# A tower kernel of interleaved transform, row gather and low-rank product: three pieces of work moved within its step

## The chip, the cores and the metric

The kernel runs on one core of one Trainium2 chip. The metric is the device time of one execution in microseconds; the time given for a kernel is the median of several runs. The profile is of one execution of its own, with its own time.

## The reference

`x` holds 64 channels of 128 rows with 64 complex weights each. Three layers follow one another; the first makes rows of 1024 from the weights, the other two work on those rows.

```python
h = tok(log_dt, Lambda, x, 1024)          # K = Re(sum_n Wc[n] * exp(dt*Lambda[n] * position))
h = h + attn(layernorm(h))
    # attn: corr = irfft(rfft(x) * conj(rfft(x))); weights, delay = top_k(corr, int(log(1024)) = 6)
    #       sum over the 6 of softmax(weights) * x[(index + delay) % 1024]
h = h + ffn(layernorm(h), W_org, lora_down, lora_up, lora_keys, Wq)
    # ffn:  x @ W_org.T + sum_e coef_e * (x @ down_e) @ up_e
    #       coef = softmax(keys @ (Wq @ mean of x over its 128 rows) / sqrt(128))
```

The output is 64 channels x 128 rows x 1024 in float32. The kernel holds a channel as one tile of 128 partitions x 1024.

## The kernel before, in words

Three phases run one after another: `tables` (constants and weight scales), `generate` (the first layer; its rows go to `k_rows` in DRAM) and `tower` (the other two layers). The change lies in `tower`, which takes most of the span.

`tower` is a software pipeline over the 64 channels. In step i (in the code 2r+u) each engine works on several channels at once, named by an offset: `has(r, u, 3)` guards the work on channel i+3, and `upto(engine, name, r, u, off)` waits until the semaphore `name` has counted channel i+off. Steps -3 to 1 are written out, 2 to 59 come from a loop of two steps, the rest are written out again. There is no scheduler: each engine works through its own list in the order in which `step` is written for it, so a wait holds back everything behind it on that engine.

The way of one channel through the steps:

- offset 4 and 3: SyncE (SP) loads the row tile `kt`. ScalarE (ACT) makes its statistics and the normalised `xn`. VectorE (DVE) and GpSimd (POOL) fold `xn` into `fo`. ACT writes `fh[:, 0]`, the float16 high half of `fo`. DVE writes `fh[:, 1]`, the low half (L1018), and counts `fold_lo`. SP waits for it and transposes both halves with one DMA into `foT` (L753), whose end counts `fold_turned`. SP also stores `kt` twice over into `k_twice` (L762), from which the gathers read.
- offset 2: TensorE (PE) waits for `fold_turned` and runs `forward` (L1132, 24 matmuls). ACT squares the result into `sq`, DVE adds to the power `pw` (L1014), PE transposes `pw` (4 transposes, L1146), ACT and DVE split it into `pT`, and PE runs `backward` (L1140, 12 matmuls). DVE adds up the correlation `cb`, takes its maxima and writes the `lag` indices, which count `vals_ready`. From them POOL issues five indirect DMAs, the gathers of 128 shifted rows (L831). ACT and DVE make the softmax weights `wfac` and count `wf_ready`. ACT writes `part_sum` from the loaded tile `kb` (L939, `acc0_done`), after which SP loads the next `kb` (L767).
- offset 1: DVE adds the five gathered tiles `gb` to `part_sum` one by one (`gather_sum`, L972); the fifth writes `x2` (L976) and also waits until the output stored from that buffer two channels earlier is out. Statistics, the normalised `x2n` on ACT (L917), then PE transposes it (8 transposes, `t3_done`); ACT and DVE split the result into the halves of `xT` (L930, L1089), and DVE makes the scores `sc` (L1096).
- offset 0: PE turns `sc` into `mean` (L1159), and runs the down product (L1108, 24 matmuls), the base product (`base`, L1115, 8 chunks of 6 matmuls) and the up product (`lora_up`, L1123, 4 chunks of 6 matmuls), with the transposes of `hs` between. DVE adds `acc` into `x2` (L984) one step later and SP stores it (L748).

PE's list of one step is: mean, down product, `forward`, base chunks 0 and 1, transposes of `pw`, transposes of `hs`, base chunks 2 and 3, `backward`, base chunks 4 to 7, up chunks before `ROW_AT`, the 8 transposes of `x2n`, the remaining up chunks. The constant stands at the end of PE's program:

```python
TURN_AT, BACK_AT, ROW_AT = 2, 4, 2
```

Of the kernel before, what the change touches and what calls it, by code (L numbers as in the profile page):

```python
# [11 lines left out]
ALU = mybir.AluOpType  # L12
# [578 lines left out]
def tower(nc, v):  # L591
# [8 lines left out]
    with ExitStack() as ctx:  # L600
        def sb(name, shape, dt=F32):
            return ctx.enter_context(nc.sbuf_tensor(name, shape, dt))

        def sem(name):
            return ctx.enter_context(nc.semaphore(name))
# [8 lines left out]
        fo = sb("fo", [P, 4, Q])  # L614
        fh = sb("fh", [P, 2, 4 * Q], F16)
        foT = sb("foT", [P, 2, 8, P], F16)
# [63 lines left out]
        S = {n: sem(n) for n in names}  # L680
# [16 lines left out]
        def at(r, u, i):  # L697

            return isinstance(r, int) and 2 * r + u == i

        def has(r, u, off):

            return not isinstance(r, int) or 0 <= 2 * r + u + off < NT

        def upto(eng, name, r, u, off, per=1, short=0):

            sm = S[name]
            if isinstance(r, int):
                if 2 * r + u + off >= 0:
                    eng.wait_ge(sm, per * (2 * r + u + off + 1) - short)  # L710
            else:
                eng.wait_ge(sm, r * (2 * per) + per * (u + off + 1) - short)
# [10 lines left out]
        source_ready = sem("source_ready")  # L723

        @block.sync
        def _(sp):
            def number(r, mult, add):
                return mult * r + add if isinstance(r, int) else sp.snap(r * mult + add)

            def step(r, u):  # L730
                t4, t3, tm = ((u + o) % 2 for o in (4, 3, -1))
                row4, row3, rowm = (number(r, 2 * H, (u + o) * H) for o in (4, 3, -1))
                xn_need = number(r, 2, u + 3)
                out_need = number(r, 2, u)
                dbl_need = number(r, 32, 32 * ((u + 2) // 2 + 1))
                gone_need = number(r, 2, u + 2)
                init_need = number(r, 2, u + 3)

                fold_need = number(r, 2, u + 4)
                if has(r, u, 4):  # L740

                    if not isinstance(r, int) or 2 * r + u + 2 >= 0:
                        sp.wait_ge(S["xn_ready"], xn_need)
                        sp.wait_ge(doubled[t4], dbl_need)
                    sp.dma_start(kt[:, t4], k_rows[bass.ds(row4, H), :]).then_inc(k_loaded[t4], 16)
                if has(r, u, -1):
                    sp.wait_ge(S["out_ready"], out_need)
                    sp.dma_start(out_rows[bass.ds(rowm, H), :], x2[:, tm]).then_inc(out_stored[tm], 16)  # L748
                if has(r, u, 3):

                    sp.wait_ge(S["fold_lo"], fold_need)
                    sp.sem_inc(source_ready, 1)
                    sp.dma_start(foT[:, :, :, :].rearrange("p a c h -> p (a c) h"),  # L753
                                 fh[:, :, :].rearrange("p a f -> p (a f)"), transpose=True).then_inc(S["fold_turned"], 16)
                if has(r, u, 3):

                    for copy in range(2):
                        if has(r, u, 1):
                            sp.wait_ge(S["x2_ready"], gone_need)
                        else:  # L760
                            sp.wait_ge(k_loaded[t3], 16 * ((2 * r + u + 3) // 2 + 1))
                        sp.dma_start(copies[t3][copy], kt[:, t3]).then_inc(doubled[t3], 16)  # L762
                if has(r, u, 3):

                    if has(r, u, 2):
                        sp.wait_ge(S["acc0_done"], init_need)
                    sp.dma_start(kb[:, :], k_rows[bass.ds(row3, H), :]).then_inc(base_loaded[t3], 16)  # L767


            sp.dma_start(kt[:, 0], k_rows[0:H, :]).then_inc(k_loaded[0], 16)  # L770

            sp.dma_start(down_st, down.rearrange("(c p) o -> p c o", p=P)).then_inc(down_loaded, 16)
            sp.dma_start(half[:, :, :], w_chunks[:, WH:IC]).then_inc(half_loaded, 16)
            step(-2, 1)
            sp.dma_start(up_st[:, :, :], up.rearrange("(c p) o -> p c o", p=P)).then_inc(up_loaded, 16)
            steps(sp, step, FIRST + 1)
            for u in range(2):
                sp.wait_ge(out_stored[u], 16 * NT // 2)
                sp.wait_ge(doubled[u], 32 * NT // 2)
# [164 lines left out]
        def _(dve):  # L944
            V = nc.vector

            def ts(out, in0, a, b=None, op0=ALU.mult, op1=ALU.bypass):
                return V.tensor_scalar(out, in0, a, b, op0, op1)
# [30 lines left out]
            def step(r, u):  # L979
# [25 lines left out]
                    ts(coef[:, :], ex8[:, :], soft[:, 3:4]).then_inc(S["coef_ready"], 1)  # L1005
                if has(r, u, 1):
                    upto(dve, "acc0_done", r, u, 1)
                    for s in range(0, 4):
                        gather_sum(r, u, s)
                if has(r, u, 2):  # L1010

# [1 line left out]
                    upto(dve, "sq_done", r, u, 2)  # L1013
                    V.tensor_tensor(pw[:, :], sq[:, 0], sq[:, 1], ALU.add).then_inc(S["p_ready"], 1)  # L1014
                    V.tensor_copy(nk[:, :], n1[:, u % 2]).then_inc(S["kept1"], 1)
                if has(r, u, 3):
                    upto(dve, "fold_hi", r, u, 3)
                    V.tensor_tensor(fh[:, 1], fo[:, :, :].rearrange("p a b -> p (a b)"), fh[:, 0], ALU.subtract)\  # L1018
                        .then_inc(S["fold_lo"], 1)
                if has(r, u, 2):  # L1020
                    upto(dve, "pT_hi", r, u, 2)
                    V.tensor_tensor(pT[:, 1].rearrange("p c h -> p (c h)"), tr[:, 0],
# [37 lines left out]
                if has(r, u, 2):  # L1060

                    t = u % 2
                    upto(dve, "wexp_done", r, u, 2)
                    stt(wsum[:, 1:2], e4[:, 0:1], wsum[:, 0:1], e4[:, 1:2], ALU.add, ALU.add)
                    dve.drain()
                    V.reciprocal(rsum[:, 0:1], wsum[:, 1:2])
                    dve.drain()
                    V.tensor_tensor(rsum[:, 1:2], rsum[:, 0:1], nk[:, 0:1], ALU.mult)
                    dve.drain()
                    ts(wf[:, t, 0:3], e4[:, 0:3], rsum[:, 1:2])  # L1070
                    ts(wf[:, t, 3:4], e4[:, 3:4], rsum[:, 1:2], 1.0, ALU.mult, ALU.add)
                    V.tensor_copy(wf[:, t, 4:5], nk[:, 1:2])
                    dve.drain().then_inc(S["wf_ready"], 1)
                if at(r, u, -3):

                    dve.wait_ge(down_hi, 1)
                    stt(d16[:, 1], down_st, scale[:, 1:2], d16[:, 0], ALU.mult, ALU.subtract).then_inc(down_lo, 1)
# [22 lines left out]
        def _(pe):  # L1100
# [51 lines left out]
            def step(r, u):  # L1152
# [43 lines left out]
                    transposes(tr_flat, x2n[:, :], 8).then_inc(S["t3_done"], 1)  # L1196
                if has(r, u, 0):
                    lora_up(range(ROW_AT, RC)).then_inc(S["acc_done"], 1)
            TURN_AT, BACK_AT, ROW_AT = 2, 4, 2
            steps(pe, step)  # L1200


# [26 lines left out]
```

## Time and profile before

| | |
|---|---|
| median of 3 runs | 2183.85 us (2181.75 to 2183.93) |
| the profiled execution | 2181.88 us, span 2180.1 us |
| PE busy | 1877.9 us, 86% of the span |
| DVE busy | 1678.8 us, 77% |
| ACT busy | 1149.3 us, 53% |
| POOL busy | 622.1 us, 29% |
| DMA queue of SP | 260.29 MB, 36.6% of 16 engines' span |
| DMA queue of POOL (the gathers) | 167.79 MB, 24.1% |

The span is the time from the first to the last instruction of the profiled execution; 1.8 us of its time lie around it. A busy share is an average over three phases with different limits. From about 370 us to about 2110 us the profile repeats itself with a period of about 28.5 us, one step of `tower`, with the granted TensorE clock at 1.00, and the change is read from one such period. "Idle before" is the time an engine stood still before an instruction, with the one that released it.

### The profile page before, as it was taken

What the parts mean: (1) busy time and instruction counts of PE and PEld (TensorE: products, weight loads), DVE (VectorE), ACT (ScalarE), POOL (GpSimd) and SP (SyncE); (2) the same over time, 40 slices, a digit from 0 to 9 for tenths busy, and PEclk for the clock granted to TensorE, in tenths of its full rate; (3) what the DMA queues carried; (4) which work ended last, traced back from release to release, by engine and by line L of the source; (5) the groups of instructions that cost most, each with busy time, mean ns of one, the idle gap of its engine ahead of it and who ended that gap; (6) DMA issues with size and microseconds to landing.
All of it is one profiled execution on the core that took longest, in us unless ns stands there. A gap on an engine that the chain in (4) does not pass through costs nothing.

```text
span 2180.1 us, 33425 instructions
## 1 busy us (share of the span) xinstructions
PE 1877.9 (86%) x10132; PEld 1064.8 (49%) x10132; DVE 1678.8 (77%) x3392; ACT 1149.3 (53%) x3291; POOL 622.1 (29%) x787
## 2 busy tenths in 40 slices
PE   0477624999999999999999999999999999999998
PEld 0355412555555555555555555555555555555554
DVE  8999738777777777877777777778777777777773
ACT  6799854455544544544555445445545554454432
POOL 3000033333333233333333332333333333333320
PEclk9988856999999999999999999999999999999999
DMA  5377775666666565666566665656666666665642
GB/s 216 88 221 229 213 240 160 202 200 210 211 197 195 191 205 197 209 212 199 198 209 212 197 196 191 203 199 207 212 201 197 208 212 198 195 196 199 200 158 78
DMA packets 253192, 428.37 MB, mean 196 GB/s; under 512 B 145392, under 2 KB 145776, under 8 KB 253040
## 3 DMA queue, kind: packets, MB, share of 16 engines
q1 hardware_dynamic: 207088, 260.29, 36.6%
q0 software_dynamic: 46080, 167.79, 24.1%
q8 instruction: 11, 0.18, 0.0%
q14 instruction: 13, 0.11, 0.0%
HBM read 260.25 MB, written 134.22 MB: 181 GB/s over the span
## 4 chain that ended last, share of the span: by engine, by line
PE 33%; DVE 28%; issue 13%; ACT 7%; DVEq 6%; DMA 1%; ACTq 0%; SPq 0%
PE acc L1115 23%; DVE part_sum L972 14%; ACT xT L930 6%; PE fe L1140 4%; DVE evn L994 4%; PE tr L1146 3%; DVE fo L999 2%; DVE xT L1089 2%; DVEq L996 2%; DVE pw L1014 2%; DVE x L984 2%; DVEq L990 2%; PE acc L1123 1%; PE hps L1108 1%; DVEq L1004 1%
## 5 line engine op out<-in xcount | busy, mean ns | idle before, releaser
L1115 PE MATMUL acc<-w,xT 128*128 128x512 f16 x3072 | 694.0, 379 | 0.0
L1115 PEld LDWEIGHTS acc<-w,xT 128*128 128x128 f16 x3072 | 300.4, 98 | 321.9
L831 POOL DMA_INDIRECT gb<-k_twice,lag x320 | 307.0, 959 | 187.0 <-DVEq L1059 107.9
L1123 PE MATMUL acc<-u,hT 128*128 128x512 f16 x1536 | 352.2, 379 | 0.0
L1108 PE MATMUL hps<-d,xT 128*128 128x512 f16 x1536 | 343.5, 380 | 0.0
L972 DVE SCALAR_TENSOR_TENSOR part_sum<-gb,wfac,part_sum 128x1024 f32<-128x1024 f32 x256 | 328.6, 1283 | 14.4
L817 POOL TENSOR_TENSOR n<-c,mhalf 128x1 f32<-128x1 f32 x64 | 36.6, 572 | 843.8 <-DVEq L962 843.8
L1089 DVE TENSOR_TENSOR xT<-tr,xT 128x512 f16<-128x512 f32 x128 | 88.5, 692 | 235.7 <-ACT xT L930 235.7
L930 ACT ACTIVATE xT<-tr 128x128 f16<-128x128 f32 x512 | 133.6, 293 | 212.1 <-issue 201.5
L1108 PEld LDWEIGHTS hps<-d,xT 128*128 128x128 f16 x1536 | 151.3, 101 | 167.7 <-issue 2.4
L1123 PEld LDWEIGHTS acc<-u,hT 128*128 128x128 f16 x1536 | 150.2, 98 | 167.1
L1132 PE MATMUL fe<-fwd,foT 128*128 128x256 f16 x1536 | 180.0, 274 | 32.5 <-DMA foT<-fh 31.2
L583 PE MATMUL ps_k<-wav,wp 128*128 128x256 f32 x512 | 135.6, 431 | 69.9 <-DVE wp L567 69.9
L1132 PEld LDWEIGHTS fe<-fwd,foT 128*128 128x128 f16 x1536 | 151.0, 98 | 64.9 <-issue 31.6
L872 ACT ACTIVATE fh<-fo 128x1024 f16<-128x1024 f32 x64 | 67.7, 1057 | 197.5 <-DVE fo L1000 197.5
L583 PEld LDWEIGHTS ps_k<-wav,wp 128*128 128x128 f32 x512 | 110.8, 219 | 94.4 <-ACT kst L523 41.5
L899 ACT ACTIVATE osb<-fe 128x257 f32<-128x257 f32 x64 | 24.8, 387 | 209.6 <-PE fe L1140 209.6
L532 ACT ACTIVATE pr<-wb,s2b 128x64 f32<-128x64 f32 x512 | 123.8, 335 | 15.0 <-DVE s2b L549 15.0
L890 ACT ACTIVATE pT<-tr 128x512 f16<-128x512 f32 x64 | 38.2, 597 | 177.3 <-PE tr L1146 177.3
L879 ACT ACTIVATE hs<-hps,coef 128x64 f32<-128x64 f32 x512 | 111.0, 326 | 13.6 <-PE hps L1108 13.5
L930 ACT ACTIVATION_READ_ACCUMULATOR xT<-tr 128x1 f32 x512 | 114.7, 224 | 0.0
L807 POOL TENSOR_TENSOR odd<-xn 128x511 f32<-128x511 f32 x64 | 86.2, 1346 | 88.9 <-ACT xn L861 88.9
(191 smaller groups left out, 2787.2 us busy)
## 6 DMA issues: line engine op xcount, KB each, us to landing
k_twice<-kt SPq DMA_DIRECT2D x128, 512.0 KB, 3.7
k_rows<-kst SPq DMA_DIRECT2D x64, 512.0 KB, 6.2
kt<-k_rows SPq DMA_DIRECT2D x64, 512.0 KB, 7.8
kb<-k_rows SPq DMA_DIRECT2D x64, 512.0 KB, 7.4
out<-x SPq DMA_DIRECT2D x64, 512.0 KB, 8.3
gb<-k_twice,lag POOLq DMA_INDIRECT x320, 6.5
wa<-in_w_re SPq DMA_DIRECT2D x16, 256.0 KB, 2.8
wb<-in_w_im SPq DMA_DIRECT2D x16, 256.0 KB, 3.0
```

Of the source, the lines that this page charges most:

```text
L532: last = nc.scalar.activation(pr[:, u, j, k], wb[:, u, j], ACT.Copy, scale=s2b[:, u, j, k:k + 1])
L583: last = nc.tensor.matmul(ps[:, j, q * PART:(q + 1) * PART], wp[:, u, j, 2 * q:2 * q + 2].rearrange("p a c -> p (a c)"), wav[:, u, j], sta ...
L831: G.indirect_dma_start(gb[:, s], None, twice[u % 2], bass.IndirectOffsetOnAxis(ap=lag[:, s:s + 1], axis=0)).then_inc(gathered[s], 16)
L879: last = A(hs[:, e * R:(e + 1) * R], hps[:, e * R:(e + 1) * R], ACT.Copy, scale=coef[:, e:e + 1])
L930: last = A(xT[:, t, 0, c], tr[:, b, (c % 4) * P:(c % 4 + 1) * P], ACT.Copy, accum_out=xsum[:, c:c + 1])
L972: stt(part_sum[:, :], gb[:, s], weight, part_sum[:, :], ALU.mult, ALU.add)
L994: V.tensor_tensor(evn[:, 1:HALF], xn[:, 1:HALF], xn[:, L - 1:HALF:-1], ALU.add)
L1089: V.tensor_tensor(xT[:, t, 1, 4 * b:4 * b + 4].rearrange("p c h -> p (c h)"), tr[:, b], xT[:, t, 0, 4 * b:4 * b + 4].rearrange("p c h -> p ...
L1108: m = mm(hps[:, :], x[:, a, c], d16[:, b, c], start=first, stop=last)
L1115: m = mm(acc[:, o], x[:, a, c], w16[:, b, c, o * 512:(o + 1) * 512], start=c == 0 and (a, b) == (0, 0), stop=False, skip_group_check=True)
L1123: m = mm(acc[:, o], hT[:, a, c], u16[:, b, c, o * 512:(o + 1) * 512], start=False, stop=c == RC - 1 and a == 1, skip_group_check=True)
L1132: m = mm(fe[:, part // 2, (part % 2) * Q:(part % 2 + 1) * Q], foT[:, a, 2 * part + c], fwd[:, b, 2 * part + c], start=c == 0 and (a, b) == ...
```

## The change

It moves three things and adds or removes no computation.

1. PE: `ROW_AT` goes from 2 to 1. The 8 transposes of `x2n` stand behind one up chunk, and three chunks follow.
2. DVE: of the five gathered sums, the fourth (`s` = 3) moves from ahead of the power `pw` to behind it and the small copy `nk`.
3. DVE and SP: the low half of the fold, `fh[:, 1]`, moves from behind `pw` to behind the softmax weights `wf_ready`, and ahead of the `xT` halves. On SP the transposing DMA, which waits for it, moves from ahead of the two `k_twice` stores to behind them, ahead of the `kb` load.

```diff
@@ sync: step @@
                 if has(r, u, 3):
 
-                    sp.wait_ge(S["fold_lo"], fold_need)
-                    sp.sem_inc(source_ready, 1)
-                    sp.dma_start(foT[:, :, :, :].rearrange("p a c h -> p (a c) h"),
-                                 fh[:, :, :].rearrange("p a f -> p (a f)"), transpose=True).then_inc(S["fold_turned"], 16)
-                if has(r, u, 3):
-
                     for copy in range(2):
...
                         sp.dma_start(copies[t3][copy], kt[:, t3]).then_inc(doubled[t3], 16)
+                if has(r, u, 3):
+
+                    sp.wait_ge(S["fold_lo"], fold_need)
+                    sp.sem_inc(source_ready, 1)
+                    sp.dma_start(foT[:, :, :, :].rearrange("p a c h -> p (a c) h"),
+                                 fh[:, :, :].rearrange("p a f -> p (a f)"), transpose=True).then_inc(S["fold_turned"], 16)
@@ vector: step @@
                     upto(dve, "acc0_done", r, u, 1)
-                    for s in range(0, 4):
+                    for s in range(0, 3):
                         gather_sum(r, u, s)
...
-                if has(r, u, 3):
-                    upto(dve, "fold_hi", r, u, 3)
-                    V.tensor_tensor(fh[:, 1], fo[:, :, :].rearrange("p a b -> p (a b)"), fh[:, 0], ALU.subtract)\
-                        .then_inc(S["fold_lo"], 1)
+                if has(r, u, 1):
+                    gather_sum(r, u, 3)
...
                     dve.drain().then_inc(S["wf_ready"], 1)
+                if has(r, u, 3):
+                    upto(dve, "fold_hi", r, u, 3)
+                    V.tensor_tensor(fh[:, 1], fo[:, :, :].rearrange("p a b -> p (a b)"), fh[:, 0], ALU.subtract)\
+                        .then_inc(S["fold_lo"], 1)
@@ tensor @@
-            TURN_AT, BACK_AT, ROW_AT = 2, 4, 2
+            TURN_AT, BACK_AT, ROW_AT = 2, 4, 1
```

How the lists stand on three engines, before and after. The change adds lines above, so line numbers shift by 2 in places (L1123 becomes L1125, L1146 becomes L1148, L1018 becomes L1074, L753 becomes L761).

TensorE, one step of the steady state, from the up product on. Before:

```order
L1123 MATMUL acc<-u,hT 128x512 [waits hT_lo]
L1123 MATMUL acc<-u,hT 128x512 x11
L1146 MATMUL tr<-ident,x2n 128x128 [waits hT_lo,pT_lo,x2n_ready]
L1146 MATMUL tr<-ident,x2n 128x128 x7
L1123 MATMUL acc<-u,hT 128x512 x12
```

With the change:

```order
L1125 MATMUL acc<-u,hT 128x512 [waits hT_lo]
L1125 MATMUL acc<-u,hT 128x512 x5
L1148 MATMUL tr<-ident,x2n 128x128 [waits hT_lo,pT_lo,x2n_ready]
L1148 MATMUL tr<-ident,x2n 128x128 x7
L1125 MATMUL acc<-u,hT 128x512 x18
```

Six matmuls of the up product moved from ahead of the transposes of `x2n` to behind them.

VectorE, one step, the sums of the gathered tiles and the power. Before:

```order
L972 SCALAR_TENSOR_TENSOR part_sum<-gb,wfac,part_sum 128x1024 [waits gathered2]
L972 SCALAR_TENSOR_TENSOR part_sum<-gb,wfac,part_sum 128x1024 [waits gathered3]
L1014 TENSOR_TENSOR pw<-sq 128x512 [waits sq_done,t2_done]
L1015 COPY nk<-n 128x2
L1018 TENSOR_TENSOR fh<-fo,fh 128x1024 [waits fold_hi]
```

With the change, there:

```order
L972 SCALAR_TENSOR_TENSOR part_sum<-gb,wfac,part_sum 128x1024 [waits gathered2]
L1014 TENSOR_TENSOR pw<-sq 128x512 [waits sq_done,t2_done]
L1015 COPY nk<-n 128x2
L972 SCALAR_TENSOR_TENSOR part_sum<-gb,wfac,part_sum 128x1024 [waits gathered3]
L1020 TENSOR_TENSOR pT<-tr,pT 128x512 [waits pT_hi]
```

And at the low half's new place, near the end of the same step:

```order
L1066 TENSOR_TENSOR rsum<-rsum,nk 128x1
L948 TENSOR_SCALAR wfac<-e,rsum 128x3
L948 TENSOR_SCALAR wfac<-e,rsum 128x1
L1070 COPY wfac<-nk 128x1
L1074 TENSOR_TENSOR fh<-fo,fh 128x1024 [waits fold_hi]
L712 ISA
L1091 TENSOR_TENSOR xT<-tr,xT 128x512 [waits xT_hi]
```

The power comes one sum earlier, and the low half stands between the softmax weights and the low halves of `xT`.

SyncE, one step of the loop, between the output store and the `kb` load. Before:

```order
L748 DMA out<-x 128x1024
L751 REGISTER_ALU
L753 DMA_TRANSPOSE foT<-fh 128x16x128 [waits fold_lo]
L759 REGISTER_ALU
L762 DMA k_twice<-kt 128x1024 [waits x2_ready] x2
L767 ISA [waits acc0_done]
```

With the change:

```order
L748 DMA out<-x 128x1024
L753 REGISTER_ALU
L756 DMA k_twice<-kt 128x1024 [waits x2_ready] x2
L759 REGISTER_ALU
L761 DMA_TRANSPOSE foT<-fh 128x16x128 [waits fold_lo]
L767 ISA [waits acc0_done]
```

The transposing DMA changed places with the two stores.

## Rows read from the trace of the kernel before

**Rows 1.** The page's head: the span.
```profile
span 2180.1 us, 33425 instructions
```
**Rows 2.** Chain that ended last, in order: start us, us, what.
```profile
371.11 2.59 PE acc L1115 x12
373.70 0.90 PE tr L1146 x8
...
403.10 2.59 PE acc L1115 x12
...
1373.26 2.59 PE acc L1115 x12
```
**Rows 3.** Timeline, TensorE, one step: start us, us, what [idle before <-releaser].
```profile
1218.13 0.39 PE L1159 MATMUL mean<-sc,mean_of 128*128 128x8 f32 x2 [0.92 <-DVE sc L1096]
...
1223.55 2.78 PE L1132 MATMUL fe<-fwd,foT 128*128 128x256 f16 x24
...
1226.17 2.75 PE L1115 MATMUL acc<-w,xT 128*128 128x512 f16 x12
...
1229.54 0.66 PE L1146 MATMUL tr<-ident,pw 128*128 128x128 f32 x4 [0.62 <-DVE pw L1014]
...
1242.16 1.04 PE L1146 MATMUL tr<-ident,x2n 128*128 128x128 f32 x8
```
**Rows 4.** Timeline, VectorE and ScalarE, the same step.
```profile
1223.27 5.36 DVE L972 SCALAR_TENSOR_TENSOR part_sum<-gb,wfac,part_sum 128x1024 f32<-128x1024 f32 x4
...
1226.43 1.03 ACT L885 ACTIVATE sq<-fe 128x1024 f32<-128x1024 f32 x1 [0.72 <-PE fe L1132]
...
1229.47 1.22 DVE L1018 TENSOR_TENSOR fh<-fo,fh 128x1024 f16<-128x1024 f32 x1
...
1237.81 1.23 ACT L917 ACTIVATE x2n<-x,n 128x1024 f32<-128x1024 f32 x1
...
1240.97 0.14 DVE L1072 COPY wfac<-nk 128x1 f32<-128x1 f32 x1
...
1243.28 0.28 ACT L930 ACTIVATE xT<-tr 128x128 f16<-128x128 f32 x1 [3.37 <-issue]
```
**Rows 5.** Timeline, SyncE and GpSimd: DMA issues of the same step.
```profile
1218.04 0.34 SPq L767 DMA_DIRECT2D kb<-k_rows  x1
...
1219.80 0.36 SPq L748 DMA_DIRECT2D out<-x  x1
...
1230.79 1.80 SPq L753 DMA_TRANSPOSE foT<-fh  x1
...
1240.38 1.05 POOL L831 DMA_INDIRECT gb<-k_twice,lag  x1 [1.55 <-DVEq L1059]
...
1241.73 0.94 POOL L831 DMA_INDIRECT gb<-k_twice,lag  x1 [0.30 <-issue]
...
1245.46 0.93 POOL L831 DMA_INDIRECT gb<-k_twice,lag  x1 [0.30 <-issue]
```
**Rows 6.** DMA view at single issues: KB each, us to landing (gathers issued 1241.73, 1245.46).
```profile
foT<-fh SPq DMA_TRANSPOSE x1, 4.3
...
gb<-k_twice,lag POOLq DMA_INDIRECT x1, 5.8
...
gb<-k_twice,lag POOLq DMA_INDIRECT x1, 8.9
...
out<-x SPq DMA_DIRECT2D x1, 512.0 KB, 7.9
```
**Rows 7.** DMA view, windows 1204.5:1205, 1221:1221.5, 366.5:367: packets, MB, engines' share.
```profile
q1 hardware_dynamic: 420, 0.11, 117.8%
...
q0 software_dynamic: 59, 0.20, 101.0%
...
q0 software_dynamic: 30, 0.11, 52.1%
q1 hardware_dynamic: 26, 0.09, 46.2%
```

## The prediction

> **What bounds the kernel now.** I read the page's head first: a span of 2180.1 us [rows 1], against 2181.88 us for that execution, so 1.8 us lie around it. Then the chain of work that ended last. Its pieces repeat: the base chunks 2 and 3 start at 403.10 and, 34 periods later, at 1373.26 [rows 2], so a period is 970.16 / 34 = 28.53 us. The steady part runs from about 370 to about 2110 us, which is 1740 / 28.53 = 61 periods. What one period is worth, times 61, is what the change is worth.
>
> Next the timeline of TensorE for one period, from its `mean` at 1218.13 to the next at 1218.13 + 28.53 = 1246.66 [rows 3]. The reader is to see that it stands still in two places only. Twelve base matmuls take 2.59 us [rows 2]. Base chunks 0 and 1 start at 1226.17, so PE could transpose `pw` at 1228.76, but does so at 1229.54: gap one, 0.78 us, released by `pw`. (The view shows 0.62, since the modelled end of the last matmul is later.) In the first step of the chain the same transposes follow 2.59 us behind with no gap at all, 371.11 to 373.70 [rows 2], so the gap can close. The `x2n` transposes start at 1242.16, take 0.90 [rows 2, 3], and the last two up chunks 2.59: PE could run `mean` at 1245.65 and does at 1246.66. Gap two, 1.01 us, released by the scores. Together **1.79 us a period**; all else on PE is back to back, so this is the most that reordering can give: 61 x 1.79 = 109 us.
>
> The chain behind the gaps is DVE (scores, fold, four sums, `pw`), PE (to the `x2n` transposes), ACT and DVE (`xT`, scores). It is a loop of 28.53 us, 1.79 longer than PE's own work.
>
> **The change, part by part.**
>
> *Fourth sum behind `pw`.* Four sums take 5.36, 1.34 each [rows 4]. With three, DVE is through at 1223.27 + 4.02 = 1227.29. `pw` then waits for `sq`, over at 1227.46 [rows 4]. Before, from the end of the sums (1228.63) to PE's transposes it took 0.91; now 1227.46 + 0.91 = 1228.37, some 0.4 ahead of the 1228.76 at which PE comes free. Gap one closes: **-0.78 us**. If `sq` hands over 0.15 late the cover still holds. The sum itself runs in DVE time that was the low half's.
>
> *`ROW_AT` 1.* Six up matmuls (half of 2.59, 1.30) go behind the `x2n` transposes. These start 1.30 + 0.78 = 2.08 earlier, at 1240.08. `x2n` ends at 1239.04 even if nothing of it moves [rows 4], so PE does not wait. From these transposes to `mean` the ACT and DVE work took 1246.66 - 1242.16 = 4.50; it is now over at 1244.58. PE itself needs 0.90 + 18 matmuls (3.89): 1244.87. PE ends last, by 0.29, and gap two closes: **-1.01 us**. The next `mean` is at 1244.87, a period of 26.74.
>
> *Low half behind the weights.* 1.22 us of DVE [rows 4] leave the stretch behind `pw` and come in behind the last `wfac`, which ended at 1241.11 [rows 4], now 0.78 earlier, 1240.33. So the low half ends at 1241.55. DVE's next work waits for four `xT` pieces of ACT, which start at 1243.28 - 2.08 = 1241.20 and take about 0.28 each [rows 4], so not before 1242.2. Cover 0.6: cost nothing. Were that cover gone (weights late by over 0.6), each later tenth would first eat the 0.29 ahead of `mean`.
>
> *The transposing DMA.* SP issued it 0.1 behind the low half (1229.47 + 1.22, issue at 1230.79 [rows 4, 5]); now at 1241.65. Its issue takes 1.80 [rows 5]; on SP the `kb` load stands behind it, and that one was issued 0.1 ahead of `mean` [rows 3, 5], so about 1244.8, after 1243.45: SP delays nobody. The two `k_twice` stores, now ahead of it, no longer wait for its issue; gain nothing, since the gathers come 7 us later. PE needs the result for `forward`, 1223.55 - 1218.13 = 5.42 behind `mean` [rows 3], so at 1250.29, some 8.5 us from issue to landing. Alone it lands in 4.3 [rows 6]. But now it is issued 2.05 behind the first gather (1240.38 - 0.78 = 1239.60), among 2.6 MB of gathers. This is the price in dispute.
>
> Its own run: 0.11 MB in half a microsecond with all engines busy [rows 7], so 524 KB take 2.4. The Trainium skill (DMA: Bandwidth & Descriptors, Latency and other measured facts) gives 261 GB/s for a strided DMA transpose, which would make it 2.0; the row shows some 220 GB/s, and I use 2.4.
>
> How queues share. The `kb` load was issued at 1218.04, and in the window 1221 to 1221.5 only the gather queue q0 moves (59 packets), none of q1 [rows 5, 7]. A transfer that comes behind a backlog seems to wait for the backlog. Yet near 366.5, where a load was issued ahead of the last gather, q0 and q1 move 30 and 26 packets side by side [rows 7]: no strict preference of gathers. I read both as first come, first served.
>
> Then the transfer runs behind gathers 0 and 1, and perhaps mixed with gather 2, issued 0.5 behind it. Gather 1 landed 1241.73 + 5.8 - 1240.38 = 7.15 behind the first issue [rows 5, 6], now 1246.75. Plus 2.4: 1249.15. With gather 2 between (524 KB at 0.20 MB per half us, 1.3 [rows 7]): 1250.45. PE wants it at about 1250.15. So from no wait to 0.3; as its small packets may also meet gather 3, I take **0.4 us** of new wait ahead of `forward`. The bounds for the range: 0 (nothing can make it a gain), and 5.8, if it lands only after every gather (below).
>
> Pipeline fill: the low half moves onto DVE's path once (1.22) and a sum leaves it (1.34): 0, within 2 either way.
>
> Sum: 61 x (-1.79 + 0.4) = -85. 2181.9 - 85 = 2097; the median of the runs is 2 above the profiled execution: **2100 us**.
>
> **The rivals.**
>
> *Taking turns (full gain).* Transfer and gathers share from the start, in equal shares of bytes: it lands after 4.3 + 2.4 = 6.7, ahead of 8.5, and no wait appears. For it: the 30 and 26 packets near 366.5. Against it: `kb`, which did not share. 2181.9 - 109 + 2 = 2075. The Trainium skill (DMA: Bandwidth & Descriptors, Queues, rings and completion order) states this rule: each DMA engine goes round-robin between its queues, a packet at a time. By that rule this case holds; by the `kb` window the trace disagrees.
>
> *Behind all gathers (slower).* The transfer is 128 small packets an engine (420 packets for 0.11 MB, 256 bytes each, against 4 KB [rows 7]). If gathers go first, or each small packet waits for a large one, it is finished only after them. The last gather landed 1245.46 + 8.9 - 1240.38 = 14.0 behind the first issue, now 1253.6; plus 2.4 is 1256.0, a wait of 5.8. On most engines gathers end some 10 behind the first issue (1221.5 in that step, whose first gather was one period ahead of 1240.38): 1249.6 + 2.4 = 1252.0, a wait of 1.9. The case decides from a wait of 1.79, that is a landing time of 10.3 us. It costs 61 x (0.1 to 4.0) = 6 to 245 us; with a wait of 3, 61 x 1.2 = 73, so 2257. For it: `kb` saw no service for 3 us. Against it: at the time of issue only two gathers are queued.
>
> *The output store.* It is on q1 behind the transfer. It was issued at 1219.80 and landed after 7.9, 9.6 behind `mean` [rows 5, 6]. The gathers now start 1.0 later against `mean`, and the transfer adds 2.4: 13.0. The fifth sum, which waits for it, wants to start near 12.6 (it stood behind the low half, over at 1230.69, and one `pT` piece of 0.7, less 0.78). A wait of 0.4 to 1.0 on DVE delays indices, gathers and transfer alike: 24 to 61 us given back, 2124 to 2161.
>
> **How the numbers follow.** My forecast (wait 0 to 1, 2096 +/- 35) has 0.38, taking turns 0.21, behind all gathers 0.32 (0.28 slower, 0.04 about even), the store 0.09 (0.05 faster, 0.02 even, 0.02 slower). 0.2% is 4.4 us, about what a measurement of this kernel can tell from no change. Faster 0.64, same 0.06, slower 0.30. The range starts at 2065, the full gain and the fill's and a run's spread, and reaches up into the slower case to 2215 (a wait of 2.3), past which I leave a little under 0.2.
>
> **What would show it.** Right: PE waits for `pw` and for the scores near zero; `forward` waits 0.4 a period for the DMA; the transposing DMA lands after about 9 us; `mean` to `mean` 27.1. Taking turns: it lands under 8 and the period is 26.7. Behind all gathers: landing over 10.3 and a wait of 2 us or more ahead of L1134. The store: DVE waits ahead of the fifth sum. Wrong altogether: PE waits for `x2n`, or for the scores with DVE at the low half just before.

## The result and the profile after

The changed kernel takes **2662.05 us** (median of 4 runs, 2656.88 to 2697.7), against 2183.1 us for the kernel before in the same comparison: a ratio of 1.2187 (95% interval 1.2163 to 1.2211). It is slower by a fifth. The ratio leaves out the longest of the four runs, which fell in a slower state of the chip. The forecast was 2100 us with a range of 2065 to 2215, so both the number and the sign are wrong.

The page's head and its tenths of the span:

```profile
span 2658.5 us, 33425 instructions
...
PEclk9888578988898888988888998888898888998889
...
DMA foT<-fh 37%; PE acc L1117 25%; PE fe L1134 11%; PE fe L1142 3%; DVE fh L1074 3%; PE tr L1148 2%; PE acc L1125 1%; DMA kt<-k_rows 1%; DVE wfac L948 1%; DVE wsum L1062 1%; PE hps L1110 0%; DVE rsum L1064 0%; DVE rsum L1066 0%; DVEq L1071 0%; DVEq L996 0%
```

The row PEclk no longer stands at full clock, and the transposing transfer, which was not on the chain, now makes 37% of it. One turn of that chain (start us, us, what):

```profile
1296.48 17.14 DMA foT<-fh
...
1313.67 5.06 PE fe L1134 x24
...
1321.32 0.87 PE tr L1148 x8
...
1332.78 1.24 DVE fh L1074
...
1334.11 14.68 DMA foT<-fh
```

It is a closed loop, and a new one: `forward` of one channel, `backward` behind it with base chunks between them, softmax weights, low half of the next channel, the transfer, `forward` again. From 1191.48 to 1767.89 the transfer is issued 17 times, so a step takes 576.41 / 16 = 36.0 us, against 28.53 before [rows 2].

Both TensorE stalls of the kernel before are gone. In the view of waits between 1200 and 1800 us (us in total, times, longest), PE has one line, and DVE has a new one:

```profile
PE fe L1134 <- DMA foT<-fh: 119.9, 17, 10.2
DVE part_sum L972 <- DMA gb<-k_twice,lag: 97.7, 27, 7.1
```

`pw` and the scores no longer appear as releasers of PE. The timeline of the step shows why the transfer waits where it stands (against [rows 3, 4, 5]):

```profile
1331.93 1.05 POOL L831 DMA_INDIRECT gb<-k_twice,lag  x1 [1.55 <-DVEq L1057]
1333.28 1.54 POOL L831 DMA_INDIRECT gb<-k_twice,lag  x1 [0.30 <-issue]
1334.11 2.74 SPq L761 DMA_TRANSPOSE foT<-fh  x1
1335.12 0.94 POOL L831 DMA_INDIRECT gb<-k_twice,lag  x1 [0.30 <-issue]
1336.37 0.94 POOL L831 DMA_INDIRECT gb<-k_twice,lag  x1 [0.30 <-issue]
1337.61 0.94 POOL L831 DMA_INDIRECT gb<-k_twice,lag  x1 [0.31 <-issue]
...
1348.84 4.56 PE L1134 MATMUL fe<-fwd,foT 128*128 128x256 f16 x24 [6.18 <-DMA foT<-fh]
```

The transfer is issued 2.2 us behind the first gather, where 2.05 was forecast, with two gathers ahead of it and three behind. It lands 14.7 us later, and `forward` starts after a stall of 6.2 us and takes 4.56 us in place of 2.78 [rows 3]. The DMA view, same stretch (median us to landing), against 4.3, 5.8 to 8.9 and 7.9 in [rows 6]:

```profile
kb<-k_rows SPq DMA_DIRECT2D x16, 512.0 KB, 15.6
...
out<-x SPq DMA_DIRECT2D x16, 512.0 KB, 17.0
gb<-k_twice,lag POOLq DMA_INDIRECT x81, 15.4
foT<-fh SPq DMA_TRANSPOSE x16, 15.2
```

Not only the moved transfer is slow: everything in flight with it is. (The two `k_twice` stores, issued 10 us ahead of it, land after 3.1 us as they did after 3.6.) The windows of that wait (PE, PEld, DVE, ACT, POOL busy, clock, share of the DMA engines, GB/s):

```profile
1313.60:1316.00 2.40, 2.33 (x12) 1.65 (x13) 1.28 (x1) 2.22 (x8) 0.00 (x0) 0.50 0.92 372
1318.50:1321.00 2.50, 2.50 (x15) 1.19 (x13) 1.12 (x3) 1.02 (x1) 0.00 (x0) 1.00 0.10 39
1337.30:1342.50 5.20, 5.20 (x27) 2.27 (x25) 4.85 (x9) 1.03 (x3) 3.96 (x5) 1.00 0.97 121
1342.50:1348.80 6.30, 0.16 (x1) 0.00 (x0) 2.64 (x3) 0.00 (x0) 0.00 (x0) 0.75 1.12 134
```

Two things are to be seen. With transfer and gathers both under way the engines are taken on the average of these windows (shares 0.97 and 1.12) and move 121 and 134 GB/s, a third of the 372 that they move in the first row, once the transfer is over. And behind the stall `forward` runs at a granted clock of 0.50, the 1.2 GHz level, where the base chunks a few us later have 1.00.

### The profile page after: what moved, and what is told of

The parts are those of the page before. It is cut to its first block, busy times and chain, and to the rows that moved or that the text cites. A ratio compares the mean times of both kernels' runs of the same rounds, so it can differ in the third digit from the quotient of the medians.

```text
span 2658.5 us, 33425 instructions
## 1 busy us (share of the span) xinstructions
PE 1993.7 (75%) x10132; PEld 1136.0 (43%) x10132; DVE 1695.7 (64%) x3392; ACT 1148.0 (43%) x3291; POOL 662.8 (25%) x787
## 4 chain that ended last, share of the span: by engine, by line
PE 43%; DMA 38%; DVE 6%; issue 1%; DVEq 1%; ACT 1%; SPq 0%; ACTq 0%
DMA foT<-fh 37%; PE acc L1117 25%; PE fe L1134 11%; PE fe L1142 3%; DVE fh L1074 3%; PE tr L1148 2%; PE acc L1125 1%; DMA kt<-k_rows 1%; DVE wfac L948 1%; DVE wsum L1062 1%; PE hps L1110 0%; DVE rsum L1064 0%; DVE rsum L1066 0%; DVEq L1071 0%; DVEq L996 0%
## 5 line engine op out<-in xcount | busy, mean ns | idle before, releaser
L1134 PE MATMUL fe<-fwd,foT 128*128 128x256 f16 x1536 | 308.4, 392 | 511.4 <-DMA foT<-fh 511.4
L1134 PEld LDWEIGHTS fe<-fwd,foT 128*128 128x128 f16 x1536 | 209.9, 140 | 619.7 <-DMA foT<-fh 452.3
L831 POOL DMA_INDIRECT gb<-k_twice,lag x320 | 344.8, 1077 | 184.6 <-DVEq L1057 106.2
L1125 PE MATMUL acc<-u,hT 128*128 128x512 f16 x1536 | 352.3, 379 | 0.0
L1125 PEld LDWEIGHTS acc<-u,hT 128*128 128x128 f16 x1536 | 150.3, 98 | 167.1
L1014 DVE TENSOR_TENSOR pw<-sq 128x512 f32<-128x512 f32 x64 | 44.3, 692 | 220.4 <-ACT sq L885 220.2
L885 ACT ACTIVATE sq<-fe 128x1024 f32<-128x1024 f32 x64 | 65.4, 1023 | 140.9 <-PE fe L1134 140.9
## 6 DMA issues: line engine op xcount, KB each, us to landing
kt<-k_rows SPq DMA_DIRECT2D x64, 512.0 KB, 16.8
gb<-k_twice,lag POOLq DMA_INDIRECT x320, 15.2
```

The source lines that it names most:

```text
L831: G.indirect_dma_start(gb[:, s], None, twice[u % 2], bass.IndirectOffsetOnAxis(ap=lag[:, s:s + 1], axis=0)).then_inc(gathered[s], 16)
L1125: m = mm(acc[:, o], hT[:, a, c], u16[:, b, c, o * 512:(o + 1) * 512], start=False, stop=c == RC - 1 and a == 1, skip_group_check=True)
L1134: m = mm(fe[:, part // 2, (part % 2) * Q:(part % 2 + 1) * Q], foT[:, a, 2 * part + c], fwd[:, b, 2 * part + c], start=c == 0 and (a, b) == ...
```

## The experiments

**Set 1: which part does it?** Each part alone, and all but the fold's.

`e1_row`: `ROW_AT` 1 alone.

```diff
-            TURN_AT, BACK_AT, ROW_AT = 2, 4, 2
+            TURN_AT, BACK_AT, ROW_AT = 2, 4, 1
```

> The kernel before with ROW_AT = 1 alone. By my theory the transposing DMA beside the gathers is the whole loss, so this edit is a gain by itself: the x2n transposes come 1.30 us earlier and the gap ahead of mean (1.01 us a period) goes, 61 periods, 2183 - 62 = 2121 us; the gap ahead of the pw transposes stays or grows a little (the loop DVE to PE shortens as a whole by at most 1.30). Rival, that the up chunk order itself costs (the out sum on DVE later, the loop no shorter): 2183 or more.

Measured 2104.57 us, ratio 0.9638 (0.9622 to 0.9654): 78.7 us gained, more than the 62 forecast. It is 1.29 us a step, which fits the whole 1.30 by which the loop gets shorter and not only the gap of 1.01.

`e2_sum`: the fourth sum behind `pw` alone.

```diff
-                    for s in range(0, 4):
+                    for s in range(0, 3):
...
+                if has(r, u, 1):
+                    gather_sum(r, u, 3)
```

> The kernel before with the fourth sum behind pw and nk, ahead of the low half, alone. By my theory the gap of 0.78 us ahead of the pw transposes goes: 2183 - 61 x 0.78 = 2135 us, and fold and transfer stay where they were, so the transposing DMA still lands in 4.3 us. Rival, that the two sums in a row now delay x2 and what hangs on it: no gain, 2183.

Measured 2135.84 us, 0.9781 (0.9765 to 0.9797).

`e3_row_sum`: both of these, with the low half and the transfer where they were.

> Both of these and no move of the low half. My theory: both gaps close, 2183 - 61 x 1.79 = 2074 us; if x2n, now with the low half still ahead of the fifth sum, comes late for the earlier transposes, some of it stays: up to 2110. Rival, that the three moves only work together: not under 2150.

Measured **2082.03 us**, 0.9536 (0.952 to 0.9552). `e4_fold`: the low half and its transfer moved, the other two not.

> The move of the low half and of its transfer alone. My theory: the transfer beside the gathers lands after some 15 us as in the changed kernel, while the budget is the same or a little larger (the step is longer by 1.8), so the loss is nearly all here: 2183 + 480 = 2660 us, 2620 to 2700. Rival, that the other two edits bring it about by cutting the time between low half and forward past a point (1.8 us): then this one is within 2183 to 2300.

Measured 2697.84 us, 1.2348 (1.2327 to 1.2369); the transfer lands after 16.8 us, the gathers after 16.7. So the two moves of PE and DVE are worth 101 us together, where 109 was priced, and the whole loss is the third's.

**Set 2: what about the moved transfer?** `f1_gathers_wait`: the changed kernel, but GpSimd issues no gather until the transfer has landed.

```diff
                     upto(pool, "vals_ready", r, u, 2)
+                    if has(r, u, 3):
+                        upto(pool, "fold_turned", r, u, 3, 16)
```

> The changed kernel with one wait more: GpSimd issues the five gathers only when the transposing DMA of the same step has landed. If the collision is the cause, the DMA lands in 4.3 us and each gather in 9 or less, and the DMA of the fold is no more what forward waits for; but the gathers and POOL's part of the fold behind them start some 6 us later, so the time is not the full gain: 2200 to 2450 us. Rival, that the DMA is slow for its own place in the step (its issue while ACT and DVE work on xT, the kb load behind it): it still takes over 10 us, and the time is over 2660.

The transfer lands after 4.2 us again, gathers after 7.7, `kb` after 3.7. At the new place of the program, with no gathers beside it, it is the old transfer. The time, 2539.25 us (1.1632, 1.1613 to 1.1652), was above my range: the later gathers, and GpSimd's fold behind them, make a wait of their own (us in total, times, longest, from 1200 to 1800):

```profile
ACT fh L874 <- POOL fo L814: 175.0, 18, 10.4
POOL gb L833 <- DMA foT<-fh: 144.3, 17, 8.5
...
PE tr L1150 <- DVE pw L1016: 101.4, 18, 6.3
```

`f2_plain_copy`: a plain copy of the same 524 KB in rows of 4 KB in the transfer's place. `f3_small_copy`: the same in pieces of 256 bytes, got by writing the 16 blocks of 128 in reverse order. The edit of `f3_small_copy` (`f2_plain_copy` has the copy straight, without the blocks):

```diff
-                    sp.dma_start(foT[:, :, :, :].rearrange("p a c h -> p (a c) h"),
-                                 fh[:, :, :].rearrange("p a f -> p (a f)"), transpose=True)
+                    sp.dma_start(foT[:, :, :, :].rearrange("p a c h -> p (a c) h")[:, ::-1, :],
+                                 fh[:, :, :].rearrange("p a (c h) -> p (a c) h", h=P))
```

> The changed kernel with the transposing DMA replaced by a plain copy of the same 512 KB from fh to foT (the fold is not transposed, so the values behind it differ). If the bytes beside the gathers are the cause, foT still lands after 12 to 16 us and the time stays near 2660. If the transposing itself or its small packets are, the copy takes its turn like the other 4 KB transfers, lands in 5 to 8 us, and the kernel gets the full gain of the other moves: 2070 to 2110.

> As f2, but the copy writes the 16 blocks of 128 in reverse order, so that it goes in pieces of 256 bytes like the transposing DMA (values differ again). If small packets that each wait for a 4 KB one are the cause (128 an engine, each behind up to 0.16 us): foT lands after 12 to 18 us, time 2600 or more. If it is the transposing, the small copy lands in under 9 us and the time is 2070 to 2150.

The copy in long rows lands after 6.8 us, and nothing waits for it: 2061.0 us (0.9443, 0.9428 to 0.9459). This is the time that the change would have had with a transfer that takes its turn, the case of the rival "taking turns", which had 6.7 us and 2075. In pieces of 256 bytes it lands after 11.8 us, `forward` waits 62.6 / 19 = 3.3 us, and the time is 2397.75 (1.0963, 1.0931 to 1.0995), but the gathers stay at 7.4. That lies between what the two theories had asked for (2600 or more, and 2070 to 2150): the small pieces cost 215 us without any transposing, and are not the whole loss of 479. Its queue windows of half a microsecond (q0 the gathers, q1 SP's: packets, MB, engines' share), from 1326.5, 1327 and 1328:

```profile
q0 software_dynamic: 35, 0.14, 74.4%
q1 hardware_dynamic: 34, 0.01, 7.7%
...
q0 software_dynamic: 45, 0.18, 87.6%
q1 hardware_dynamic: 54, 0.01, 12.2%
...
q1 hardware_dynamic: 507, 0.13, 114.1%
q0 software_dynamic: 6, 0.02, 8.2%
```

In the first two windows the queues move about as many packets each, and so about one sixteenth of the bytes for the one with pieces of 256. The third shows that this does not hold throughout: there the small pieces have the engines nearly to themselves, with gathers still under way. The Trainium skill (DMA: Bandwidth & Descriptors, Queues, rings and completion order) has each DMA engine go round between its queues packet by packet; the first two windows agree, with 35 against 34 and 45 against 54, the third, with 6 against 507, doesn't. What I drew from it, equal shares of bytes, holds only between packets of one size.

`g1_small_copy_early` is the control: the copy in pieces of 256 bytes at the place of the kernel before.

> The kernel before with its transposing DMA replaced by the copy in pieces of 256 bytes of f3, in the old place, where no gather runs (the fold is not transposed). It gives that copy's time alone. If small pieces are slow only beside 4 KB transfers, it lands in 5 us or less; if the copy is slow by itself, in about 11 as in f3. The kernel's time stays near 2183 either way, since forward is 21 us away.

It lands after 4.2 us and the kernel takes 2183.23 us in its one run. Small pieces alone cost nothing; beside the gathers they do.

`g2_thin_gathers`: gathers of 16 elements a row, the transposing transfer as changed.

```diff
-                        G.indirect_dma_start(gb[:, s], None, twice[u % 2],
+                        G.indirect_dma_start(gb[:, s, 0:16], None, twice[u % 2],
```

> The changed kernel with gathers of 16 elements a row (64 bytes in place of 4 KB, as many packets; the sums add stale columns for the rest). If the time that each 4 KB packet takes is what the small packets of the transposing DMA wait for, it lands in under 6 us, and the kernel gets the full gain, 2060 to 2090. If the number of gather packets is what counts, over 8 us, and 2200 or more.

Transfer 4.3 us, 2061.68 us (0.9445, 0.9431 to 0.946). `g3_even_rows`: full gathers, all from an even start.

```diff
-                                             bass.IndirectOffsetOnAxis(ap=lag[:, s:s + 1], axis=0))
+                                             bass.IndirectOffsetOnAxis(ap=fixed[:, 0:1], axis=0))
```

> The changed kernel with a constant index tile: the gathers stay indirect and 4 KB a row, but each row begins at its even start (every sum adds the unshifted row). If the uneven start of the gathered rows makes the difference between f4 (transposing DMA 10.4 us, loads 6.5) and the changed kernel (15.2 and 15.4), this one is like f4: about 10.4 and 6.5 us, 2240 us in all. If it is the indirect form, it is like the changed kernel: about 15 and 15, 2660.

2701.06 us (1.2366, 1.2312 to 1.242), transfer 16.2, gathers 16.3. So it is the bytes of the gathers, or the size of their packets, which `g2_thin_gathers` doesn't tell apart, and neither their number nor where their rows start.

**Set 3: the form of the gathers, or their order?** `f4_plain_loads`: plain loads of GpSimd in place of the gathers.

```diff
-                        G.indirect_dma_start(gb[:, s], None, twice[u % 2],
-                                             bass.IndirectOffsetOnAxis(ap=lag[:, s:s + 1], axis=0)).then_inc(gathered[s], 16)
+                        G.dma_start(gb[:, s], copies[u % 2][0]).then_inc(gathered[s], 16)
```

> The changed kernel with the five gathers replaced by plain loads of whole rows from k_twice, issued by GpSimd on the same queue (every sum then adds the unshifted row). If any load from DRAM beside the transposing DMA makes it slow: foT lands after 12 to 16 us, time 2550 to 2700. If it is the gathers' scattered 4 KB rows that matter: under 9 us and 2070 to 2150.

2238.85 us (1.0248, 1.0231 to 1.0265), transfer 10.4, loads 6.5. It looked as if the indirect form did it. But the timeline shows that the experiment changed something else as well, the order:

```profile
1303.02 2.72 POOL L831 DMA_DIRECT2D gb<-k_twice  x5 [1.39 <-DVEq L1056]
1305.42 5.86 SPq L761 DMA_TRANSPOSE foT<-fh  x1
```

All five are issued ahead of the transfer. `h2_spaced_loads` puts two small products of GpSimd between one load and the next, so that three stand ahead and two behind (the changed kernel has two and three), and the transfer is issued 3.9 us behind the first load:

```diff
                         G.dma_start(gb[:, s], copies[u % 2][0]).then_inc(gathered[s], 16)
+                        if s < GATHERS - 1:
+                            for k in range(2):
+                                G.tensor_tensor(spare[:, s, k], mean_of[:, :], mean_of[:, :], ALU.mult)
```

> The kernel with plain loads in place of the gathers (rows from fixed places, so the weighted sum adds unshifted rows), with two small products of GpSimd between one load and the next, so that the loads are issued one by one on both sides of the transposing transfer, as the gathers are, and not all ahead of it. If it is the indirect form that collides with the transposing transfer, nothing much changes against the plain loads at once: transfer about 10, loads about 7, 2230 to 2300 us. If it is that further loads come in behind the transfer, the transfer lands after 14 to 16, the loads take over 12, and the time is 2500 to 2750 us.

2713.46 us (1.2438, 1.2388 to 1.2487): plain loads collapse too. The transfer takes 15.1 us. The median load takes 6.1 and not over 12, as I had written, since only two of five stand behind the transfer: at 1303.90 and 1305.23 they take 13.9 and 14.2, the three ahead 4.3 to 5.9. `h1_behind_gathers` was to put the transfer behind all five gathers, by a count that GpSimd's queue gives behind them.

> The changed kernel, with the transposing transfer held until GpSimd has issued all five gathers (some 4 us later than in the changed kernel), but not until they have landed. If any overlap of the two slows both (so far: together they move at some 121 GB/s with the engines' share at 1), the transfer still lands 12 to 16 us behind its issue, the gathers still take over 10, and the time is 2650 to 2900 us. If only gathers that come behind the transfer's issue are what spoils it, and a transfer behind the whole backlog just takes its place in it, the transfer lands 6 to 9 us behind its issue, the gathers take 7 to 8 as before the change, and the time is 2300 to 2450 us.

2597.24 us (1.1929, 1.1871 to 1.1986), transfer 14.0, gathers 12.0. It did not test what it was built for: the queue counts ahead of the work still in it, and SP issued at 1316.57, behind the second gather (1315.69) and ahead of the third (1317.53), where the changed kernel has it too. Why it is 65 us faster than the changed kernel was not looked into. `h4_behind_all` and `h5_spaced_behind` count by a small product that GpSimd executes behind its five DMAs; the first with gathers, the second with the spaced loads of `h2_spaced_loads`.

```diff
+                if has(r, u, 3):
+                    upto(pool, "fold_lo", r, u, 3)
+                    G.tensor_tensor(mark[:, :], mhalf[:, :], mhalf[:, :], ALU.mult).then_inc(S["fold_go"], 1)
...
-                    sp.wait_ge(S["fold_lo"], fold_need)
+                    sp.wait_ge(S["fold_go"], fold_need)
```

> The changed kernel, with the transposing transfer held until a small product of GpSimd that stands behind all five gathers has run. (In the run before of this kind GpSimd's queue counted early, and its transfer was issued behind the second gather, as in the changed kernel.) The transfer comes some 6.5 us behind the first gather, and no gather behind it. If it is gathers that come in while the transfer is under way that slow both, the gathers take 7 to 8 us again, the transfer moves once they are out of the way and lands 6 to 10 us behind its issue, and the time is 2380 to 2540 us, all of its loss the later issue. If any overlap with a backlog of gathers slows both, the transfer lands over 13 us behind its issue, the gathers take over 10, and the time is over 2700 us.

> The kernel with spaced plain loads in place of the gathers, with the transposing transfer held in the same way until all five loads have been issued (some 6.5 us behind the first). The only thing that differs from the spaced loads before is which side of the transfer loads 4 and 5 stand on. If loads that come in behind the transfer are what spoiled it, the transfer lands 5 to 8 us behind its issue, all loads take about 6, and the time falls from 2713 to 2220 to 2330 us. If the spacing or the overlap itself did it, the transfer still takes over 10 us and the time stays over 2500 us.

`h4_behind_all`: 2437.82 us (1.1174, 1.1152 to 1.1196). `h5_spaced_behind`: 2308.5 us (1.0592, 1.0551 to 1.0632). In both the transfer is issued over 6 us behind the first gather or load, in place of 2.2 (changed kernel) and 3.9 (`h2_spaced_loads`), and lands in half the time. What is left of the loss is still a wait: with gathers the transfer lands 6.9 + 7.6 = 14.5 us behind the first of them, `forward` waits 72.2 / 18 = 4.0 us a step for it and then takes 86.4 / 18 = 4.8. The DMA view of `h4_behind_all`:

```profile
gb<-k_twice,lag POOLq DMA_INDIRECT x95, 6.7
foT<-fh SPq DMA_TRANSPOSE x18, 7.6
```

and of `h5_spaced_behind`, where against `h2_spaced_loads` the transfer comes 2.7 us later and so behind loads 4 and 5. That it is the order and not the later time is shown with `f4_plain_loads`, whose transfer is issued 2.4 us behind the first load, with all five ahead, and spoils nothing either:

```profile
gb<-k_twice POOLq DMA_DIRECT2D x100, 512.0 KB, 5.6
...
foT<-fh SPq DMA_TRANSPOSE x20, 6.7
```

The queue windows tell the two orders apart. `f4_plain_loads`, all loads ahead, 1308.5 to 1309.5, 1310.5 to 1311.5 and 1313.5 to 1314.5:

```profile
q0 software_dynamic: 93, 0.33, 97.4%
...
q0 software_dynamic: 80, 0.27, 97.2%
q1 hardware_dynamic: 79, 0.02, 8.9%
...
q1 hardware_dynamic: 1132, 0.29, 127.4%
```

`h2_spaced_loads`, two behind, 1309.5 to 1310.5 and 1310.5 to 1311.5:

```profile
q0 software_dynamic: 14, 0.05, 61.0%
q1 hardware_dynamic: 45, 0.01, 41.2%
...
q0 software_dynamic: 18, 0.07, 113.6%
q1 hardware_dynamic: 90, 0.02, 22.7%
```

In the first the loads run at 0.33 MB a microsecond, then both queues side by side with as many packets each and 0.29 together, then the transfer alone at 0.29: no collapse at any point, so packets of both kinds side by side are not enough for the collapse. In the second the two queues together don't reach a tenth of a MB, though the engines are taken; over the 9 us from 1308.5 to 1317.5 it is 150 GB/s, at a share of 1.09. The packets themselves take longer there: 113.6% of 16 engines' microsecond over 18 packets is 1.0 us for one of 4 KB, where 97.4% over 93 is 0.17. The changed kernel shows the same from 1344.5 to 1345.5:

```profile
q0 software_dynamic: 15, 0.06, 135.9%
q1 hardware_dynamic: 40, 0.01, 10.1%
```

**A version that loses nothing?** `e3_row_sum` leaves some 0.4 us a step of wait for `pw`. `g4_two_sums` puts the third sum behind `pw` too, and the low half behind the low half of `pT`, the transfer ahead of the gathers.

> e3 taken further: third and fourth sum behind pw, the low half behind pT's low half, the transfer where it was before. In e3 a gap of 0.45 us a period is left ahead of the pw transposes, with DVE through its three sums after sq is ready. Theory: pw now starts on sq, the gap goes, 61 x 0.4 = 24 us less than e3: 2058 us. Rival, that x2 and all behind it come 0.6 us or more later and the scores bind again: 2075 to 2100.

2081.55 us (0.9537, 0.9524 to 0.955), the same as `e3_row_sum` and in the range of the rival. In `e3_row_sum` the chain runs through DVE, with its fold beside GpSimd's:

```profile
1306.67 1.93 DVE L994 TENSOR_TENSOR evn<-xn 128x511 f32<-128x511 f32 x1
1306.77 1.28 POOL L807 TENSOR_TENSOR odd<-xn 128x511 f32<-128x511 f32 x1
```

and in `g4_two_sums`, where it stands a little earlier:

```profile
1305.61 0.69 DVE L994 TENSOR_TENSOR evn<-xn 128x511 f32<-128x511 f32 x1
...
1306.50 2.21 DVE L999 TENSOR_TENSOR fo<-evn 128x256 f32<-128x256 f32 x1
```

The same `evn` takes 0.69 alone and 1.93 beside `odd`; in `g4_two_sums` it is `fo` that pays. There DVE is through in time and waits for `sq` itself, and ACT waits for GpSimd's part of the fold, which stands behind the gathers (from 1200 to 1800):

```profile
ACT fh L872 <- POOL fo L814: 89.2, 21, 6.3
...
DVE pw L1014 <- ACT sq L885: 28.2, 22, 5.0
```

So the next limit there is the loop of gathers and fold on GpSimd, `hs` and `sq` on ACT, and the sums and indices on DVE; no run takes it apart. Both versions beat both kernels by far, and give up nothing of the computation.

## Why the prediction was wrong

*The bound and the two gaps: right, the size nearly.* The text has 1.79 us a step to gain, 109 us. The two moves that close them give 78.7 (`e1_row`), 47.4 (`e2_sum`) and together 101 us; with the transfer out of the way too, 122 and 121 (`f2_plain_copy`, `g2_thin_gathers`). So 109 was not quite "the most that reordering can give". From 442.48 to 1983.81 us `f2_plain_copy` runs 58 steps, 26.57 each, 0.17 under the 26.74 that I took for PE's own work: a `mean` that doesn't wait takes 0.28 us, not 0.39 [rows 3], and eight transposes 0.87, not 0.90 [rows 2]. The fold's move has its share in that: `e3_row_sum`, without it, has 26.94.

*Low half, cost nothing: right.* It starts at 1332.78 behind `wfac` and hides ahead of the `xT` halves, for which DVE still waits 0.71 and 0.34 us. *The issue on SP, delaying nobody: right*, though it takes 2.74 us in the step shown and not 1.80: it comes 2.2 us behind the first gather, where 2.05 was forecast, and the `kb` load behind it still goes out 0.12 ahead of `mean` (1337.06 and 1337.18).

*The transfer's landing: the step that failed.* The text says "I read both as first come, first served" and gets a new wait of 0.4 us from a landing of about 9, where one of 8.5 would be in time. The landing is 15.2 and the wait 119.9 / 17 = 7.05 us. Even the upper bound, 5.8 us, was the case in which the transfer runs behind all gathers *at their own pace*: every term took it that bytes in flight add up, each at its rate, and that only their order is open. `f4_plain_loads` and `h4_behind_all` show that this sum exists, if the transfer is issued last. In the change three gathers come in behind it, and then the sum does not hold: 372 GB/s becomes 121 to 134. Of the rivals "behind all gathers" had the sign and the place, with 0.32, but its price, 6 to 245 us, was half the true one. The mechanism that it names, small packets that each wait for a large one, is what `f3_small_copy` has: a landing of 11.8 us, a wait of 3.3 and a loss of 215 us, inside that price. What it did not have is that transfers issued behind this one slow it and are slowed themselves. So its sign came out for a reason that makes less than half of the loss.

*The second miss: the clock.* Nothing in the sum priced what a stall does to what comes behind it. Between 1200 and 1800 us the kernel before has 21 `forward`s of 58.5 us in all, 2.79 each. Before and after:

```profile
L1132 PE MATMUL fe<-fwd,foT 128*128 128x256 f16 x504 | 58.5, 273 | 0.0
...
L1134 PE MATMUL fe<-fwd,foT 128*128 128x256 f16 x408 | 82.5, 395 | 119.9 <-DMA foT<-fh 119.9
```

that is 82.5 / 17 = 4.85 us, 2.06 more. The terms then close: 27.14 forecast + 6.65 of wait over the 0.4 + 2.06 = 35.85 us, against 36.0 measured (with the 26.57 of `f2_plain_copy` for PE's own work it is 35.7, and 0.3 stays open). Times 61, the 8.9 too few are 540 of the 562 us by which the forecast missed.

*What is shown and what is not.* Shown: no gathers' bytes beside the transfer, no loss (`g2_thin_gathers`, and `f1_gathers_wait` for the landing); 4 KB rows in its place, no loss; small pieces without the transposing, the transfer alone is late (11.8); with it, and with large transfers of GpSimd's queue issued behind it, it is late (15 us) and so are they, whether gathers or loads; with all of them ahead, they are not slowed and it lands in 6.7 to 10.4. What is issued behind it on its own queue does not do this: in the kernel before, the two `k_twice` stores come 2.05 us behind it, and it lands in 4.3.

```profile
1232.84 1.40 SPq L762 DMA_DIRECT2D k_twice<-kt  x2
```

Not settled: why DMA engines that are taken move so little. That would need the transposing transfer in other sizes beside one plain stream, which wasn't tried.

## What to carry to other kernels

Before a transfer is moved, look at what its queue neighbours have in flight at the new place and, apart from that, what is issued *while it runs*: a sum of bytes at their rates is a floor, not a forecast, and a transfer in small pieces may get its turn by packets, not by bytes. In this kernel the transposing DMA belongs where nothing large follows it on another queue for the few us it takes. And when a stall appears on TensorE, price the work behind it at the lower clock until a row shows otherwise: here that was a quarter of the miss.

## What the runs showed of the hardware

- A transposing DMA of 524 KB lands in 4.3 us alone, 6.7 to 10.4 behind a backlog of 4 KB-row transfers of another queue, and in 14 to 16.8 if some of those are issued behind it; the gathers then take 12 to 16.7 in place of 6 to 8 (`h1_behind_gathers`, `e4_fold`), the two plain loads behind it 13.9 and 14.2.
- A count that GpSimd's queue makes behind its indirect DMAs is given before these have been issued (`h1_behind_gathers`, after the second of five); the count of an instruction that it executes is not.
- `forward` takes 5.06 us for its 24 matmuls behind a wait of 8.75, with the granted clock at 0.50 in the window shown. In single steps of other runs it took 5.17 behind 4.0 (`h4_behind_all`) and still 2.79 behind 2.1 (`h5_spaced_behind`).
- A VectorE sum of 128x511 (`evn`) takes 0.69 us alone and 1.93 beside GpSimd's difference of the same size; one of 128x256 (`fo`) takes 0.41 alone and 2.21 beside it. In the kernel before the mean of `evn` lies between, 1.32.
